# An MoE and Mamba kernel with the step orders of its five instruction streams laid anew

### What is the reference?

```python
def ffn(x):                      # 8 experts, top 2, hidden width 512
    w = softmax(x @ Wg + bg)
    top_w, top_idx = top_k(w, 2)
    cw = scatter(top_w / (top_w.sum() + 1e-8), top_idx)
    out = 0
    for e in range(8):
        out = out + cw[:, e:e + 1] * (gelu(x @ W1[e] + b1[e]) @ W2[e] + b2[e])
    return layernorm(out) * gamma + beta

def mamba(x):                    # inner width 256, 16 states, 4 taps, rank 64
    x, z = split(x @ in_proj_w)
    u = silu(causal_conv(x) + conv_b)
    dt_low, B, C = split(u @ x_proj_w)
    dt = softplus(dt_low @ dt_proj_w + dt_bias)
    h_t = exp(dt_t * A) * h_{t-1} + dt_t * B_t * u_t
    y = (h @ C + D * u) * silu(z)
    return y @ out_proj_w

x = x + 0.5 * ffn(ln(x));  x = x + mamba(ln(x));  x = x + 0.5 * ffn(ln(x))
```

### What was edited?

The lists of all five streams are laid anew. Every step of before is still there, once, and the code of the steps, the tile sizes and the numbers of buffers are as before; the banks and slots that follow from the orders change with them. The diff is cut to the middle and the scan part; the stretches left out swap neighbours in the same manner.

```diff
--- before.py
+++ after.py
@@ -47,89 +47,89 @@
...
-w1 3 0 3, base 3, w1 2 5 2, w1 2 5 3, w1 2 6 0, w1 2 6 1, w1 2 6 2, w1 2 6 3, w1 2 7 0, w1 2 7 1, w1 2 7 2, w1 2 7
-3, w2 2 5, w2 2 6, w2 2 7, w1 3 1 0, w2 3 0, w1 3 1 1, w1 3 1 2, w1 3 1 3, w1 3 2 0, w1 3 2 1, w1 3 2 2, w1 3 2 3,
-w1 3 3 0, w1 3 3 1, w1 3 3 2, w1 3 3 3, w1 3 4 0, w1 3 4 1, m_turn 2, w1 3 4 2, w1 3 4 3, in_x 2, w2 3 1, x_proj 2,
-w2 3 2, dt_proj 2, w2 3 3, w2 3 4, w1 3 5 0, w1 3 5 1, w1 3 5 2, w1 3 5 3, w1 3 6 0, w1 3 6 1, w1 3 6 2, w1 3 6 3,
-w1 3 7 0, w1 3 7 1, w1 3 7 2, w1 3 7 3, w2 3 5, w2 3 6, w2 3 7, heat 0, heat 1, heat 2, heat 3, m_turn 3, heat 4,
-in_x 3, heat 5, x_proj 3, dt_proj 3, heat 6, in_z, heat 7, heat 8, heat 9, heat 10, ysum 0 0, ysum 0 1, ysum 0 2,
-ysum 0 3, out_proj 0, ysum 1 0, turn_x 4, w1 4 0 0, w1 4 0 1, w1 4 0 2, w1 4 0 3, w1 4 1 0, w1 4 1 1, w1 4 1 2, w1 4
...
+m_turn 1, w1 2 4 3, w1 3 0 0, w1 2 5 0, in_x 1, w1 2 5 1, w2 2 3, x_proj 1, dt_proj 1, w2 2 4, base 3, w1 3 0 1, w1
+3 0 2, w1 2 5 2, w1 2 5 3, w1 3 0 3, w1 2 6 0, w1 2 6 1, w1 2 6 2, w1 2 7 0, w1 2 6 3, w1 2 7 1, w1 2 7 2, w1 2 7 3,
+w2 2 5, w2 2 6, w2 2 7, w2 3 0, w1 3 1 0, w1 3 1 1, w1 3 1 2, w1 3 2 0, w1 3 2 1, w1 3 1 3, w1 3 3 0, w1 3 2 2, w1 3
+3 1, w1 3 2 3, w1 3 3 2, w1 3 3 3, w1 3 4 0, w1 3 4 1, m_turn 2, w1 3 4 2, w1 3 4 3, in_x 2, w2 3 1, x_proj 2, w2 3
+2, dt_proj 2, w2 3 3, w2 3 4, w1 3 5 0, w1 3 5 1, w1 3 5 2, w1 3 6 0, w1 3 5 3, w1 3 6 1, w1 3 6 2, w1 3 6 3, w1 3 7
+0, w1 3 7 1, w1 3 7 2, w1 3 7 3, w2 3 5, w2 3 6, w2 3 7, heat 1, heat 3, heat 0, heat 2, m_turn 3, heat 4, in_x 3,
+heat 5, x_proj 3, dt_proj 3, heat 6, in_z, heat 9, heat 8, heat 10, ysum 0 0, ysum 0 1, ysum 0 2, ysum 0 3, out_proj
+0, ysum 1 0, turn_x 4, heat 7, logits 2, w1 4 0 0, w1 4 0 1, w1 4 0 2, w1 4 0 3, w1 4 1 0, w1 4 1 1, w1 4 1 2, w1 4
+2 0, w1 4 2 1, w1 4 1 3, w1 4 2 2, w1 4 3 0, w1 4 3 1, w1 4 2 3, w1 4 3 2, w1 4 3 3, w1 4 4 0, w1 4 4 1, w1 4 4 2,
...
-1, w1 3 0 2, w1 3 0 3, w1 2 5 2, w1 2 5 3, w1 2 6 0, w1 2 6 1, w1 2 6 2, w1 2 6 3, w1 2 7 0, w1 2 7 1, w1 2 7 2, w1
-2 7 3, fold 1 0, fold 1 1, fold 1 2, fold 1 3, fold 1 4, base 3, fold 1 5, w1 3 1 0, w1 3 1 1, w1 3 1 2, w1 3 1 3,
-w1 3 2 0, w1 3 2 1, w1 3 2 2, w1 3 2 3, w1 3 3 0, w1 3 3 1, w1 3 3 2, w1 3 3 3, w1 3 4 0, w1 3 4 1, m_turn 2, w1 3 4
+1, w1 3 0 2, w1 2 5 2, w1 2 5 3, w1 3 0 3, w1 2 6 0, w1 2 6 1, w1 2 6 2, w1 2 7 0, w1 2 6 3, w1 2 7 1, w1 2 7 2, w1
+2 7 3, fold 1 0, base 3, fold 1 1, fold 1 2, fold 1 3, fold 1 4, fold 1 5, w1 3 1 0, w1 3 1 1, w1 3 1 2, w1 3 2 0,
+w1 3 2 1, w1 3 1 3, w1 3 2 2, w1 3 3 0, w1 3 3 1, w1 3 2 3, w1 3 3 2, w1 3 3 3, w1 3 4 0, m_turn 2, w1 3 4 1, w1 3 4
 2, w1 3 4 3, fold 1 6, fold 1 7, silu 2, fold 1 8, fold 1 9, fold 1 10, fold 1 11, fold 1 12, dt_read 2, sp_tanh 2,
-sp_exp 2, fold 1 13, squares 2, w1 3 5 0, w1 3 5 1, w1 3 5 2, w1 3 5 3, w1 3 6 0, w1 3 6 1, w1 3 6 2, w1 3 6 3, w1 3
-7 0, w1 3 7 1, w1 3 7 2, w1 3 7 3, fold 1 14, fold 1 15, fold 2 0, fold 2 1, fold 2 2, fold 2 3, fold 2 4, m_turn 3,
-fold 2 5, fold 2 6, silu 3, fold 2 7, fold 2 8, fold 2 9, fade 1, fold 2 10, fade 2, dt_read 3, sp_tanh 3, sp_exp 3,
-fold 2 11, squares 3, fold 2 12, z_silu, fold 2 13, fold 2 14, fold 2 15, decay 0 2, decay 0 1, decay 0 0, decay 0
-3, decay 1 0, scale_u, decay 1 3, decay 1 1, decay 1 2, turn_x 4, w1 4 0 0, w1 4 0 1, w1 4 0 2, w1 4 0 3, w1 4 1 0,
...
+sp_exp 2, fold 1 13, squares 2, w1 3 5 0, w1 3 5 1, w1 3 5 2, w1 3 6 0, w1 3 5 3, w1 3 6 1, w1 3 6 2, w1 3 6 3, w1 3
+7 0, w1 3 7 1, fold 1 14, fold 1 15, w1 3 7 2, w1 3 7 3, fold 2 0, fold 2 1, fold 2 3, fold 2 2, fold 2 4, fade 1,
+fold 2 5, m_turn 3, fold 2 6, silu 3, fold 2 7, fold 2 8, fold 2 9, fold 2 10, dt_read 3, sp_tanh 3, sp_exp 3, fold
+2 11, fade 2, squares 3, z_silu, fold 2 12, fold 2 13, fold 2 14, fold 2 15, decay 0 2, decay 0 0, decay 0 3,
+scale_u, decay 0 1, decay 1 0, decay 1 1, decay 1 2, decay 1 3, turn_x 4, w1 4 0 0, w1 4 0 1, w1 4 0 2, w1 4 0 3, w1
...
-pre_norm 0, pre_apply 0, split 0, columns, turn_x 0, split 1, route_top 0, route_rest 0, split 2, split 3, split 4,
-split 5, pre_norm 1, gate 0 0, gate 0 1, pre_apply 1, gate 0 2, split 6, turn_x 1, mix_setup, gate 0 3, turn_x 2,
-split 7, turn_x 3, halves, gate 0 4, route_top 1, route_rest 1, gate 0 5, gate 0 6, gate 0 7, out_norm 0, out_apply
+pre_norm 0, split 0, pre_apply 0, split 1, columns, turn_x 0, split 2, route_top 0, split 3, route_rest 0, pre_norm
+1, split 4, split 5, pre_apply 1, gate 0 0, gate 0 1, split 6, gate 0 2, turn_x 1, mix_setup, gate 0 3, turn_x 2,
+turn_x 3, gate 0 4, split 7, route_top 1, route_rest 1, halves, gate 0 5, gate 0 6, gate 0 7, out_norm 0, out_apply
 0, m_norm 0, gate 1 0, m_apply 0, m_split 0, silu 0, low 0, dt_read 0, gate 2 0, ratio 0, gate 1 1, gate 1 2,
-softplus 0, suffix 0, drive 0 0, fold 0 0, fold 0 1, drive 0 3, gate 1 3, gate 1 4, gate 1 5, fold 0 2, fold 0 3,
-drive 0 6, drive 0 7, drive 0 2, drive 0 4, gate 1 6, fold 0 4, fold 0 5, gate 1 7, out_norm 1, fold 0 6, gate 2 1,
+softplus 0, suffix 0, drive 0 0, fold 0 0, fold 0 1, gate 1 3, gate 1 4, gate 1 5, fold 0 2, drive 0 6, fold 0 3,
+drive 0 3, drive 0 2, drive 0 4, drive 0 7, gate 1 6, fold 0 4, fold 0 5, fold 0 6, gate 1 7, out_norm 1, gate 2 1,
 out_apply 1, m_norm 1, fold 0 7, gate 2 2, m_apply 1, m_split 1, drive 0 5, fold 0 8, fold 0 9, fold 0 10, silu 1,
-fold 0 11, fold 0 12, low 1, fold 0 13, fold 0 14, fold 0 15, gate 2 3, dt_read 1, ratio 1, gate 2 4, softplus 1,
-suffix 1, drive 1 0, drive 1 1, gate 2 5, fold 1 0, fold 1 1, gate 2 6, fold 1 2, fold 1 3, gate 2 7, out_norm 2,
-drive 1 5, gate 3 0, fold 1 4, out_apply 2, m_norm 2, fold 1 5, m_apply 2, fade 1, m_split 2, drive 1 3, drive 1 4,
-fold 1 6, fold 1 7, silu 2, fold 1 8, fold 1 9, gate 3 1, low 2, fold 1 10, fold 1 11, drive 1 6, gate 3 2, fold 1
-12, dt_read 2, ratio 2, gate 3 3, fold 1 13, gate 3 4, softplus 2, drive 2 2, suffix 2, drive 2 1, drive 2 0, fold 1
-14, fold 1 15, gate 3 5, gate 3 6, fold 2 0, gate 3 7, out_norm 3, fold 2 1, out_apply 3, m_norm 3, fold 2 2, fold 2
-3, m_apply 3, m_split 3, fold 2 4, drive 2 3, fold 2 5, drive 2 4, fold 2 6, silu 3, fold 2 7, fold 2 8, low 3, fade
-2, fold 2 9, drive 2 5, join 1, fold 2 10, ratio 3, dt_read 3, fold 2 11, softplus 3, fold 2 12, z_silu, fold 2 13,
-fold 2 14, drive 3 1, fold 2 15, drive 3 0, drive 4 1, join 2, drive 4 2, scan 0 2, scan 0 1, carry 2, scan 0 0,
-carry 1, carry 0, drive 4 0, seen 0 0, drive 3 3, seen 0 1, seen 0 2, scan 0 3, carry 3, seen 0 3, scan 1 0, y_gate
-0, seen 1 0, m_add 0, pre_norm 2, pre_apply 2, scan 1 1, scan 1 2, drive 4 3, seen 1 2, seen 1 1, scan 1 3,
-route_top 2, seen 1 3, route_rest 2, y_gate 1, m_add 1, gate 4 0, pre_norm 3, gate 4 1, gate 4 2, pre_apply 3, gate
...
+fold 0 11, fold 0 12, low 1, fold 0 13, gate 2 3, fold 0 14, fold 0 15, dt_read 1, gate 2 4, ratio 1, softplus 1,
+suffix 1, drive 1 0, drive 1 1, fold 1 0, fold 1 1, gate 2 5, fold 1 2, gate 2 6, fold 1 3, gate 2 7, gate 3 0,
+out_norm 2, fold 1 4, out_apply 2, fold 1 5, m_norm 2, drive 1 5, m_apply 2, m_split 2, drive 1 3, fade 1, drive 1
+4, fold 1 6, fold 1 7, silu 2, fold 1 8, fold 1 9, low 2, fold 1 10, drive 1 6, fold 1 11, fold 1 12, gate 3 1, gate
+3 2, gate 3 3, ratio 2, dt_read 2, gate 3 4, softplus 2, suffix 2, drive 2 2, fold 1 13, drive 2 1, fold 1 14, fold
+1 15, gate 3 5, drive 2 0, gate 3 6, fold 2 0, gate 3 7, out_norm 3, fold 2 1, out_apply 3, m_norm 3, fold 2 2, fold
+2 3, m_apply 3, fade 2, m_split 3, drive 2 3, fold 2 4, drive 2 4, fold 2 5, fold 2 6, silu 3, fold 2 7, fold 2 8,
+low 3, drive 2 5, join 1, fold 2 9, fold 2 10, ratio 3, dt_read 3, fold 2 11, softplus 3, fold 2 12, fold 2 13,
+z_silu, fold 2 14, fold 2 15, drive 4 1, drive 3 1, join 2, drive 3 0, scan 0 2, drive 4 2, scan 0 0, scan 0 1,
+carry 0, carry 2, drive 4 0, carry 1, seen 0 0, seen 0 2, drive 3 3, seen 0 1, scan 0 3, carry 3, seen 0 3, scan 1
+0, y_gate 0, seen 1 0, m_add 0, pre_norm 2, drive 4 3, pre_apply 2, scan 1 2, scan 1 1, seen 1 2, seen 1 1, scan 1
+3, route_top 2, seen 1 3, route_rest 2, y_gate 1, m_add 1, gate 4 0, pre_norm 3, gate 4 1, gate 4 2, pre_apply 3,
...
     "pool": """
 pre_norm 0, pre_norm 1, beta 0, beta 1, out_norm 0, m_norm 0, drive 0 1, out_norm 1, m_norm 1, drive 1 2, drive 1 7,
-out_norm 2, m_norm 2, drive 2 6, drive 2 7, out_norm 3, m_norm 3, drive 3 2, pre_norm 2, pre_norm 3, beta 2, beta 3,
-out_norm 4, out_norm 5""",
+out_norm 2, m_norm 2, drive 2 6, drive 2 7, out_norm 3, m_norm 3, drive 3 2, pre_norm 2, pre_norm 3, out_norm 4,
+beta 2, beta 3, out_norm 5""",
     "sp": """
-low 0, load_b 0 3, load_b 0 1, load_b 0 0, load_b 0 2, low 1, load_b 1 0, load_b 1 3, load_b 1 1, load_b 1 2, low 2,
-load_b 2 1, load_b 2 0, load_b 2 2, load_b 2 3, low 3, load_b 3 2, load_b 3 1, load_b 3 0, load_c 3 1, load_c 3 2,
-load_b 3 3, load_c 3 0, load_c 3 3, store 4, store 5""",
+low 0, load_b 0 2, load_b 0 1, load_b 0 3, load_b 0 0, low 1, load_b 1 0, load_b 1 2, load_b 1 3, load_b 1 1, low 2,
```

(58 more changed lines are left out.)

9 lines of the change are left out of this document (7 added, 2 removed).

### What did one profiled run look like?

One profiled execution on the slowest core, in us unless ns is written; L12 is line 12 of the kernel. 1 busy time (PEld: TensorE's weight loads), 2 busy tenths in 40 slices (PEclk: granted clock), 3 DMA queues, 4 the chain that ended last, 5 costly groups with the idle time before them and its releaser, 6 DMA issues. The chain is left out here.

```text
span 260.9 us, 4679 instructions; the slowest of 8 cores (257.5 to 260.9 us)
## 1 busy us (share of the span) xinstructions
PE 218.0 (84%) x1497; PEld 191.9 (74%) x1497; DVE 197.3 (76%) x578; ACT 191.5 (73%) x454; POOL 39.2 (15%) x59
## 2 busy tenths in 40 slices
...
GB/s 137 243 257 217 69 1 0 3 5 154 170 1 3 1 3 5 166 160 0 0 1 3 168 160 3 0 1 87 323 63 102 76 0 3 1 0 4 10 3 10
DMA packets 11796, 17.03 MB, mean 65 GB/s; under 512 B 1806, under 2 KB 7932, under 8 KB 11772
## 3 DMA queue, kind: packets, MB, share of 16 engines
...
## 5 line engine op out<-in xcount | busy, mean ns | idle before, releaser
L966 ACT ACTIVATE hid<-work,cols 128x256 f32<-128x256 f32 (+1 forms) x192 | 69.7, 447 | 18.9 <-PE work L1079 12.6
L1160 PE MATMUL work<-w,hid 128*128 128x128 f32 x640 | 78.1, 277 | 0.7 <-DVE acc L724 0.6
L1160 PEld LDWEIGHTS work<-w,hid 128*128 128x128 f32 x640 | 74.3, 192 | 2.9 <-DVE acc L724 1.2
L1077 PE MATMUL work<-x_hi,w_hi 128*128 128x256 f32 x128 | 42.6, 333 | 11.0 <-ACT hid L966 7.6
L1033 ACT ACTIVATE p_y<-after,a_neg 128x256 f32<-128x256 f32 x96 | 40.7, 465 | 13.3 <-DVE drive L854 12.9
L724 DVE SCALAR_TENSOR_TENSOR acc<-work,cw,acc 128x128 f32<-128x128 f32 x80 | 24.7, 344 | 17.9 <-PE work L1160 16.3
L1078 PE MATMUL work<-x_lo,w_hi 128*128 128x256 f32 x128 | 37.8, 295 | 0.0
L1079 PE MATMUL work<-x_hi,w_lo 128*128 128x256 f32 x128 | 37.7, 295 | 0.0
L854 DVE SCALAR_TENSOR_TENSOR drive<-p_y,drive 128x256 f32<-128x256 f32 x96 | 35.7, 416 | 2.1 <-ACT p_y L1033 2.0
L1077 PEld LDWEIGHTS work<-x_hi,w_hi 128*128 128x128 f32 x128 | 26.1, 204 | 14.7 <-ACT hid L966 8.1
L443 POOL TENSOR_TENSOR drive<-dtu,bc 128x512 f32<-128x512 f32 x10 | 17.7, 1798 | 65.9 <-DVE dtu L833 40.8
...
## 6 DMA issues: line engine op xcount, KB each, us to landing
bc<-bc_scratch SPq DMA_DIRECT2D x20, 512.0 KB, 7.2
...
drive<-in_L_attn_conv_w SPq DMA_DIRECT2D x1, 512.0 KB, 8.4
...
```

The lines of the kernel that those rows point to most:

```text
L966: s.activation(hid_part(f, e, m), bank(("w1", f, e, m))[:, 0:P * PASSES[f][1]], ACT.Gelu, bias=b1_col[:, e * M + m:e * M + m + 1]).then_in ...
L1077: t_.matmul(dst, hi_w, hi_x, start=first, stop=False)
L1160: last = t_.matmul(bank(step)[:, j * D:j * D + D], hid_part(f, e, m)[:, j * P:j * P + P], w2[:, e, m, :], start=m == 0, stop=m == M - 1)
```

### How fast was the old version?

| | before |
|---|---|
| time, median of 3 runs | 261.08 us (260.2 to 262.02) |
| span of the profiled execution, slowest core | 260.9 us (cores from 257.5 to 260.9) |
| busy PE | 218.0 us, 84% |
| busy DVE | 197.3 us, 76% |
| busy ScalarE (ACT) | 191.5 us, 73% |
| busy GpSimd (POOL) | 39.2 us, 15% |
| DMA | 17.03 MB, mean 65 GB/s |

### What happened to the run time?

The kernel now needs 1.9% more time.

| | before | after |
|---|---|---|
| time, median of 4 runs | 261.55 us (260.2 to 262.31) | 266.44 us (265.88 to 268.32) |
| ratio to before | | 1.0189, 95% interval 1.0139 to 1.0238 |
| span of the profiled execution, slowest core | 260.9 us (cores from 257.5) | 264.6 us (cores from 261.6) |
| busy PE, DVE, ACT on that core | 218.0, 197.3, 191.5 us | 214.5, 191.9, 194.1 us |

In some executions of every kernel the cores of one die show a lower clock and the time is longer; the medians and ratios of the changed kernels leave such executions out (one of the kernel with fillers, 270.06 us, and one of the kernel with only the gates put ahead, 266.91 us).

A forecast was written before the change was run, and what follows sets the result against it. DVE was taken to set the pace of the middle, with work on every engine unchanged, so only idle time could move. About -0.7 us and +0.4 us summed to 260.7 us, range 257.2 to 264.2.

The forecast's parts named there:

- no change: Whole kernel: a time within 1% of before, given a chance of 0.55.
- Small reorderings elsewhere that I put at nothing: Moves outside the places the prediction summed: claimed to cost or win nothing.
- DVE's gap of 3.05 us before m_split 2: Middle, DVE idle before m_split 2: expected again, with PE's low clock (0.50, later 0.67) ahead of it.
- The forecast gain of 0.7 us: Around m_split 2: m_turn 2 one GELU earlier, about 0.4 us; drive 1 5 covering the normalisation wait, about 0.3 us.
- -0.7 and +0.4 us: Whole sum: about 0.7 us won around m_split 2, 0.4 us lost to the scan part's late load.
- The 0 to 0.8 us for a late load in the scan part: Scan part: load_c 3 2 released later, some 7.2 us of work against 7.2 us to land; 0 to 0.8 us lost.
- PE's half clock beside the scans: 140 to 160 and 190 to 202 us: PE at half clock beside a full DVE, without holding it up.
- The slower rival: Gates 3 1 to 3 3 ahead of ratio 2: about 3 us lost, 264 us; slower by over 1% had 0.22.
- The last 45 us are PE's work without gaps, in the same amount: Kernel's end: PE works without gaps in the last 45 us, its amount of work unchanged.

### Why was the prediction wrong: the loss sits in a stretch it had written off?

The measured outcome was 1.9% slower (266.44 us against 261.55; ratio 1.0189, 1.0139 to 1.0238), where 260.7 us and "no change" were forecast, with 264.2 as the upper bound.

**Main cause, shown.** In DVE's list the two halves of the layer norm of later tokens moved up: its sums (pre_norm 1) ahead of the weight splits 4 and 5, and its application (pre_apply 1) ahead of gates 0 0 and 0 1, the weighted additions of expert 0's and 1's outputs. Both wait for something late: on one core 2.65 us for the tokens and 1.25 us for GpSimd's reciprocal square root. An engine takes its list in order, so gate 0 0 started at 22.9 us instead of 20.5. The gate frees the PSUM bank that the second matmul of expert 2 (w2 0 2) needs; PE stood still for 2.26 us on that core, and for 1.0 to 3.6 us on all eight, where no such wait was before. With these moves undone and everything else left changed the kernel took 263.1 us, 1.0046 times the kernel before; with these moves alone in the old kernel it took 266.2 us, a ratio of 1.0178. With only the gates put ahead of pre_apply 1 again it took 263.8 us, so by the medians the place of pre_apply 1 makes 2.7 of the 3.3 us that both make. All other moves together made 0.1 to 0.8%.

The Trainium skill, page "Perfetto Trace Analysis", section "Tensor Engine Instruction (MATMUL, LD_WEIGHTS)", calls ScalarE, DVE and GpSimd "strict FIFO" in a note. The rows agree for DVE: splits and gates that were ready stood behind a norm that was not.

**"Small reorderings elsewhere that I put at nothing".** This is the step that failed. The sum put them at nothing; the change cost 4.9 us, and 3.3 of them came back when the two moves above were undone. The prediction read the middle and the scan part, where DVE is full, and never asked what a moved wait does in the first 45 us, where DVE has slack but PE is the full engine. There an order of DVE counts not by DVE's work but by when it frees PE's banks. The rows of before held the warning: gate 0 0 started at 20.53 us and w2 0 2 at 21.19. Gates 0 0 and 0 1 took 1.13 us together, so gate 0 0 alone, by estimate, took 0.6 of these 0.7 us, and nearly nothing was left for the 1.63 us of pre_apply 1 that was put in front.

**The expectation that DVE's gap of 3.05 us before m_split 2 (the high and low parts of unit 2's input) and the low clock ahead of it come again.** Wrong. After the change this wait is 0.81 us on seven of eight cores and 1.31 on the other, and PE's granted clock in 126 to 130 us is 1.00 on those seven and 0.57 on the other. The gap was read on the slowest core alone: before the change it was 3.05 us there, 2.0 to 2.1 on three cores and 0.7 on the other four, and only the first four had a low clock (0.50 to 0.85 in 126 to 130 us). A large wait behind a half clock on one core was taken for one of the program. The forecast gain of 0.7 us hung on that place. With the two moves of the main cause undone m_split 2 starts at 130.7 us in the median core, as before the change, so the gain isn't there. The sum itself was a tenth off: -0.7 and +0.4 us from 261.08 give 260.8, which changes nothing.

**The 0 to 0.8 us for a late load in the scan part.** This wait for C 2 didn't come: on the slowest core after, DVE goes from the product ahead (drive 4 0) through the two products with C behind it with no idle time. The scans start 3.2 us later than before and the gating of their output (y_gate 0) 4.4 us later, only because one product of 1.2 us now stands behind the first scan instead of ahead of it. PE's half clock beside the scans was read rightly for 190 to 202 us (0.50); in 140 to 160 us it had the full one (1.00).

**The slower rival: gates 3 1 to 3 3 stand together ahead of ratio 2, DVE waits for them, and with a half clock it costs 3 us.** Its 264 us came nearer to the 266.4 us than the forecast, but its place was wrong, so the nearness is luck: on the slowest core after, these gates run one after another with no idle time ahead of them. A mechanism of this kind (DVE's order holds something up, and the clock falls) acted at the head instead, and with PE, not DVE, as the engine that lost.

**"The last 45 us are PE's work without gaps, in the same amount"** held: y_gate 0 at their start is 4.4 us later than before and out_apply 5 at their end 4.3 us.

**The half clock, partly shown.** Behind the wait four of eight cores ran at 0.57 to 0.68 of the full 2.4 GHz, that is at 1.2 GHz for most of that window, and reached DVE's step mix_setup at 29.1 to 29.6 us. Three that waited 2.2 to 3.6 us and kept 1.00 reached it at 27.7 to 28.1. That prices the clock at about 1.4 us for a core at this place. At the end of the same execution nothing of it can be told: the four cores with the half clock ended at 261.6 to 264.6 us, the other four at 261.8 to 263.2. Among these is the core that had waited only 1.0 us and reached mix_setup at 26.3 us; it had the half clock later, 0.57 in 126 to 130 us, and ended at 263.1. Two filler matmuls in the wait kept all eight at 1.00, and the kernel took 265.5 us instead of 266.4, with ranges that overlap. So the wait is the larger part and the share of the clock in the slowest core's time stays open. The Trainium skill, page "TensorE: Matmul & The Clock Gate", section "What's actually happening", says that "the default state is throttled, and activity releases the throttle", with two states, 1.2 and 2.4 GHz. On the four cores the windows fit it, as on one of them: PE busy 1.74 of 4 us, then 24 matmuls in 4 us at a granted clock of 0.58, where 36 had run. The three cores that kept 1.00 had been busy 0.47 to 1.80 of the same 4 us.

**Left open.** The rest of 0.1 to 0.8% was not isolated. With the two moves of the main cause undone the median core is level with before at m_split 2 (130.7 us on both sides) and 1.3 us behind at m_apply 3, the norm of unit 3's input (165.2 against 163.9 us). By these medians of one execution each it arises between 131 and 165 us; which move makes it wasn't tried. The new wait of 0.8 to 3.1 us ahead of the first fold of unit 1, near 118 us, lies before that, and what it costs by itself wasn't tried either.
